# Adding gated expert rows to the output with indirect DMA, quad by quad, in place of a last combining stage

## The edit

Each row now carries a third extra column, GAP, the difference of its token's two logits. When a quad is loaded, VectorE and ScalarE make from it `slope = tanh(±gap/2)`, and the quad's result, halved with its bias, is multiplied by `1 + slope`, which is the gate. The attention's result is stored to the output as soon as it is made. GpSimd adds a quad's rows to the output by indirect DMAs with an add, and before a quad's four adds it waits until those of the quad before have landed, and at the first quad of a phase until the phase's tokens are stored. Rows of batches 8 and on are sent between the quads, four issues at a time, instead of two batches at a time. `y_dram` and the last stage are gone; the end waits for the scatters.

```diff
             def scatter_out(q):
-                pool.wait_ge(dest_made, q + 1)
+                if q < 0:
+                    return
+                pool.wait_ge(slope_set, q + 1)
                 pool.wait_ge(y_copied, q + 1)
+                batches, first_quad, _ = PHASES[phase_of(q)]
+                if q == first_quad:
+                    for j in range(PHASES[phase_of(q) - 1][0] if q else 0, batches):
+                        pool.wait_ge(stored[j], 16)
+                if q:
+                    pool.wait_ge(scattered[(q - 1) % YS], 16 * TILES * ((q - 1) // YS + 1))
                 for t in range(TILES):
                     pool.indirect_dma_start(
-                        y_dram, bass.IndirectOffsetOnAxis(ap=dest[:, q % DESTS, t:t + 1], axis=0),
-                        y_sb[:, q % YS, t, :], None).then_inc(scattered[q % YS], 16)
-
-            out_next = 0
+                        out_rows, bass.IndirectOffsetOnAxis(ap=dest[:, q % DESTS, t:t + 1], axis=0),
+                        y_sb[:, q % YS, t, :], None, bounds_check=T - 1, oob_is_err=False, compute_op=ALU.add
+                    ).then_inc(scattered[q % YS], 16)
+
+            def scatter_rows(j, graphs):
+                for g in graphs:
+                    for k in range(K):
+                        pool.indirect_dma_start(
+                            rows_dram, bass.IndirectOffsetOnAxis(ap=row_i[:, k, j * G + g:j * G + g + 1], axis=0),
+                            pay[:, j % SLOTS, g, :], None).then_inc(sent[j % SLOTS], 16)
+
+            def due(t):
+
+                return [j for j in range(ZONE - 5, NB) if j + (7 if j < NB - 2 else 6) == t]
...
-                while iterations(t) and n is None and out_next <= iterations(t)[0] - 2:
-                    scatter_out(out_next)
-                    out_next += 1
-            for q in range(out_next, NQ):
+                if t >= ZONE:
+
+                    for half in range(2):
+                        scatter_out(iterations(t)[half] - 3)
+                        for j in due(t):
+                            pool.wait_ge(placed, next(n for n, (_, end) in enumerate(GROUPS) if j < end) + 1)
+                            pool.wait_ge(normed2, j + 1)
+                            pool.wait_ge(token_set, j + 1)
+                            scatter_rows(j, range(half * G // 2, (half + 1) * G // 2))
+            for q in range(AFTER - 3, NQ):
                 scatter_out(q)
-
-            for j in range(NB):
-                pool.wait_ge(first_added, j + 1)
-                pool.wait_ge(y1_gated, j + 1)
-                pool.tensor_tensor(some(x_all, j), some(x_all, j), y_in[:, j % AHEAD, :, 1], ALU.add).then_inc(both_added, 1)
+                for j in due(STEPS) if q == AFTER - 3 else []:
+                    pool.wait_ge(placed, len(GROUPS))
+                    pool.wait_ge(normed2, NB)
+                    pool.wait_ge(token_set, NB)
+                    scatter_rows(j, range(G))
...
                         last = act.activation(pay[:, j % SLOTS, g, 0:D], x_all[:, j * G + g, :], ACT.Identity,
                                               bias=back[:, (j + 3) % 2, 1, g:g + 1], scale=rstd[:, (j + 3) % 2, 1, g:g + 1])
                     last.then_inc(normed2, 1)
+                    act.wait_ge(x2_done, j + 1)
+                    act.dma_start(out_dram[j], some(x_all, j)).then_inc(stored[j], 16)
...
+            def find_slope(q):
+                act.wait_ge(slope_set, q + 1)
+                wait(act, y_copied, q - 3)
+                act.activation(slope[:, q % 4], turn_of[:, q % 2], ACT.Tanh).then_inc(slope_made, 1)
...
-            for j in range(NB):
-                act.wait_ge(y_rows_in[j % AHEAD], j // AHEAD * 16 + 16)
-                for g in range(G):
-
-                    last = act.activation(y_in[:, j % AHEAD, g, 1], y_in[:, j % AHEAD, g, 1], ACT.Copy,
-                                          bias=-1.0, scale=gate[:, 1, j * G + g:j * G + g + 1])
-                last.then_inc(y1_gated, 1)
+                find_slope(i)
...
             def find_dest(q):
+
                 s = q % LOADS
                 dve.wait_ge(xg_in[s], q // LOADS * 16 + 16)
                 wait(dve, scattered[(q - DESTS) % YS], 16 * TILES * ((q - DESTS) // YS + 1))
-                dve.scalar_tensor_tensor(dest[:, q % DESTS], xg[:, s, :, SECOND], expert[:, q:q + 1], xg[:, s, :, TOKEN],
-                                         ALU.is_equal, ALU.add).then_inc(dest_made, 1)
+                dve.tensor_scalar(side[:, q % 2], xg[:, s, :, SECOND], expert[:, q:q + 1], -0.5, ALU.is_equal, ALU.add
+                                  ).then_inc(side_made, 1)
+                dve.tensor_copy(dest[:, q % DESTS], xg[:, s, :, TOKEN])
+                dve.wait_ge(side_made, q + 1)
+                wait(dve, slope_made, q - 1)
+                dve.tensor_tensor(turn_of[:, q % 2], side[:, q % 2], xg[:, s, :, GAP], ALU.mult).then_inc(slope_set, 1)
...
-                dve.tensor_copy(flat(y_sb[:, q % YS]), bank[4][:]).then_inc(y_copied, 1)
+                dve.wait_ge(slope_made, q + 1)
+
+                dve.scalar_tensor_tensor(y_sb[:, q % YS], slope[:, q % 4].unsqueeze(2).to_broadcast([P, TILES, D]), 1.0,
+                                         bank[4][:].rearrange("p (t d) -> p t d", t=TILES), ALU.add, ALU.mult).then_inc(y_copied, 1)
```

More of the change, by code:

```diff
@@ L48, in gat_moe @@
     LOADED = [(0, 1)] + [(q, min(q + 4, NQ)) for q in range(1, NQ, 4)]
-    ROW = D + 2
-    TOKEN, SECOND = D, D + 1
+    ROW = D + 3
+    TOKEN, SECOND, GAP = D, D + 1, D + 2
     assert N == P and D == P and NB % 2 == 0 and H % P == 0 and E * C + E <= P
@@ L65, in gat_moe @@
         w_dram = nc.dram_tensor("w_dram", (E, P, 2, H), F32, kind="Internal").ap()
-        y_dram = nc.dram_tensor("y_dram", (K * T + (E + E) * QUAD, D), F32, kind="Internal").ap()
-        y_load = y_dram[0:K * T, :].rearrange("(b n r) d -> b n (r d)", n=N, r=G * K)
+        out_rows = out.rearrange("b n d -> (b n) d")
         bank = [ctx.enter_context(nc.psum_tensor(f"bank{i}", [P, 512], F32)) for i in range(8)]
@@ L150, in gat_moe @@
         token = sb("token", [P, B])
[L151 to L158, removed]
+        pad = sb("pad", [P, TILES, ROW])
         NR = -(-NQ // 4) * 4
@@ L177, in gat_moe @@
         dest = sb("dest", [P, DESTS, TILES], I32)
+        side = sb("side", [P, 2, TILES])
+        turn_of = sb("turn_of", [P, 2, TILES])
+        slope = sb("slope", [P, 4, TILES])
         yT = sb("yT", [P, 2, QUAD])
@@ L189, in gat_moe @@
             sem("made"), sem("ident_made"), sem("tables_made"), sem("bias_done"), sem("bias_copied"))
-        pad_step, spare_out, pad_made, pads_out = sem("pad_step"), sem("spare_out"), sem("pad_made"), sem("pads_out")
+        pad_step, spare_out, pads_out = sem("pad_step"), sem("spare_out"), sem("pads_out")
         a_summed, wT_done, wT_copied, ws_done, ws_copied = (
@@ L208, in gat_moe @@
         experts_known = sem("experts_known")
-        gap_exp, gates_made = sem("gap_exp"), sem("gates_made")
+        stored = [sem(f"stored{j}") for j in range(NB)]
+        side_made, slope_set, slope_made = sem("side_made"), sem("slope_set"), sem("slope_made")
         xg_in = [sem(f"xg_in{i}") for i in range(LOADS)]
-        dest_made = sem("dest_made")
         gT_done, gT_high, gT_low = sem("gT_done"), sem("gT_high"), sem("gT_low")
@@ L215, in gat_moe @@
         scattered = [sem(f"scattered{i}") for i in range(YS)]
-        y_rows_in = [sem(f"y_rows_in{i}") for i in range(AHEAD)]
-        y1_gated, first_added, both_added = sem("y1_gated"), sem("first_added"), sem("both_added")
-        out_sent = [sem(f"out_sent{i}") for i in range(AHEAD)]
         HEAD, SOFT = 3, 10
@@ L298, in _ @@
                 if t == 2:
-                    sp.wait_ge(pad_step, 3)
-                    sp.dma_start(rows_dram[E * REGION:E * REGION + SPARE * QUAD, :].rearrange("(e p t) c -> p e (t c)", p=P, t=TILES),
-                                 pad[:, 0:SPARE].rearrange("p e t c -> p e (t c)")).then_inc(spare_out, 16)
+                    sp.wait_ge(pad_step, 2)
+                    for e in range(SPARE):
+                        at = E * REGION + e * QUAD
+                        sp.dma_start(rows_dram[at:at + QUAD, :].rearrange("(p t) c -> p (t c)", t=TILES),
+                                     pad[:].rearrange("p t c -> p (t c)")).then_inc(spare_out, 16)
             start_at = [sp.alloc_register(f"row_at{i}") for i in range(9)]
@@ L310, in _ @@
                 if i == PHASES[-1][1] - 1:
-                    sp.wait_ge(pad_made, 1)
                     sp.wait_ge(experts_known, len(PHASES))
@@ L318, in _ @@
                         sp.dma_start(rows_dram[bass.ds(at, QUAD), :].rearrange("(p t) c -> p (t c)", t=TILES),
-                                     pad[:, e].rearrange("p t c -> p (t c)")).then_inc(pads_out, 16)
+                                     pad[:].rearrange("p t c -> p (t c)")).then_inc(pads_out, 16)
                 if i == first_quad:
@@ L325, in _ @@
```

(65 more changed lines are left out.)

## What the kernel has to compute

```python
# x, adj: (64, 128, 128); W: (128, 128); E = 8 experts, H = 512, top 2
x = x + gat(layernorm(x), adj, W, a)          # attention over each graph, then elu
n = layernorm(x)
top_w, top_i = top_k(n @ Wg + bg, 2)          # per token, 8192 tokens
w_dense = sum(one_hot(top_i, 8) * softmax(top_w)[..., None])
out = 0
for e in range(8):
    h = gelu(n @ W1[e] + b1[e])
    out = out + w_dense[:, e:e+1] * (h @ W2[e] + b2[e])
x = x + out
```

## Baseline

| what | before |
|---|---|
| time, median of 3 runs (lowest to highest) | 539.78 us (539.64 to 543.41) |
| profiled execution: time, span | 540.88 us, 539.1 us |
| PE busy | 399.5 us (74%) |
| POOL busy | 318.5 us (59%) |
| ACT busy | 298.2 us (55%) |
| DVE busy | 293.6 us (54%) |
| scatters to `y_dram` (L397, 156 of them) | 151.4 us busy, 970 ns each |
| row scatters to `rows_dram` (L425, 128 of them) | 126.1 us busy, 985 ns each |

### One profiled run, no edit

The page is one execution under the profiler, slowest core; times in us unless marked ns, Lnnn a source line. Parts: engine busy times, 40 slices in busy tenths (PEclk is TensorE's granted clock), DMA queues, the critical chain, the costliest instruction groups (busy, mean ns, idle before and its releaser), DMA issues.

```text
span 539.1 us, 7675 instructions
## 1 busy us (share of the span) xinstructions
PE 399.5 (74%) x1726; PEld 280.4 (52%) x1726; DVE 293.6 (54%) x1161; ACT 298.2 (55%) x627; POOL 318.5 (59%) x352
## 2 busy tenths in 40 slices
PE   1547665666569889899999899899999999990000
PEld 1446554556546556566666555566666666650000
DVE  4376777767665777648657722223333333221795
ACT  2579775756576867857764333344444444430553
POOL 5021267667474057747777777777777755555454
PEclk9977766665679999999999979899999999996555
DMA  7644432524383234634655548765667665411997
GB/s 213 205 146 148 118 118 82 173 86 136 109 284 100 93 115 140 198 104 134 186 180 181 168 133 271 239 192 196 194 200 211 205 197 188 145 34 52 320 364 243
DMA packets 73756, 91.66 MB, mean 170 GB/s; under 512 B 8456, under 2 KB 53168, under 8 KB 73712
## 3 DMA queue, kind: packets, MB, share of 16 engines
q1 hardware_dynamic: 64624, 72.42, 43.3%
q0 software_dynamic: 9088, 18.76, 10.2%
HBM read 60.02 MB, written 31.13 MB: 169 GB/s over the span
## 4 chain that ended last, share of the span: by engine, by line
PE 52%; DVE 15%; ACT 11%; issue 7%; DMA 7%; POOL 5%; SPq 2%; ACTq 0%; POOLq 0%; DVEq 0%
PE bank L1095 21%; PE bank L1084 6%; PE bank L1087 5%; PE bank L1086 5%; DMA y_buf<-y_dram 4%; PE bank L1068 3%; ACT xn L479 3%; POOL rows_dram L425 3%; PE bank L1105 3%; ACT att L523 3%; PE bank L1003 2%; DVE x_all L953 2%; PE bank L1013 2%; DMA xg<-rows_dram 2%; DVE member L635 1%
## 5 line engine op out<-in xcount | busy, mean ns | idle before, releaser
L397 POOL DMA_INDIRECT y_dram<-y_sb,dest x156 | 151.4, 970 | 62.7 <-issue 45.5
L425 POOL DMA_INDIRECT rows_dram<-pay,row_i x128 | 126.1, 985 | 83.9 <-DVE pay L662 47.0
L1095 PE MATMUL bank<-act_h,w_now 128*128 128x512 f32 x312 | 156.5, 605 | 5.1 <-DVE yT L899 5.1
L556 ACT ACTIVATE act_h<-bank,b_cols 128x512 f32<-128x512 f32 x156 | 106.2, 686 | 97.0 <-PE bank L1087 96.2
L1084 PE MATMUL bank<-xT_hi,w_now 128*128 128x512 f32 x156 | 81.3, 521 | 1.5 <-issue 0.8
L1095 PEld LDWEIGHTS bank<-act_h,w_now 128*128 128x128 f32 x312 | 58.4, 192 | 35.6 <-issue 19.1
L881 DVE TENSOR_TENSOR xT_lo<-bank,xT_hi 128x512 fp32r<-128x512 f32 x39 | 26.9, 689 | 73.6 <-ACT xT_hi L546 73.5
L1086 PE MATMUL bank<-xT_lo,w_now 128*128 128x512 f32 x156 | 63.0, 404 | 0.9 <-DVE xT_lo L881 0.9
L1087 PE MATMUL bank<-xT_hi,w_now 128*128 128x512 f32 x156 | 63.0, 404 | 0.0
L899 DVE TENSOR_SCALAR yT<-bank,b_cols 128x512 f32<-128x512 f32 x39 | 29.3, 750 | 51.0 <-PE bank L1095 48.9
L907 DVE COPY y_sb<-bank 128x512 f32<-128x512 f32 x39 | 26.9, 690 | 33.8 <-PE bank L1105 29.8
(11 more groups left out here) (148 smaller groups left out, 673.4 us busy)
## 6 DMA issues: line engine op xcount, KB each, us to landing
w_now<-w_dram SPq DMA_DIRECT2D x39, 512.0 KB, 4.8
xg<-rows_dram SPq DMA_DIRECT2D x39, 260.0 KB, 3.5
w_now<-in_L_ffn_W_dram SPq DMA_DIRECT2D x39, 256.0 KB, 3.0
y_buf<-y_dram SPq DMA_DIRECT2D x16, 512.0 KB, 5.1
x_all<-in_x_dram SPq DMA_DIRECT2D x16, 256.0 KB, 4.4
adj_ring<-in_adj_dram SPq DMA_DIRECT2D x16, 256.0 KB, 3.8
w_dram<-y_sb SPq DMA_DIRECT2D x8, 512.0 KB, 3.9
out_dram<-x_all SPq DMA_DIRECT2D x16, 256.0 KB, 5.4
```

What stands on the lines that cost most here:

```text
L397: pool.indirect_dma_start(y_dram, bass.IndirectOffsetOnAxis(ap=dest[:, q % DESTS, t:t + 1], axis=0), y_sb[:, q % YS, t, :], None).then_inc ...
L425: pool.indirect_dma_start(rows_dram, bass.IndirectOffsetOnAxis(ap=row_i[:, k, j * G + g:j * G + g + 1], axis=0), pay[:, j % SLOTS, g, :], ...
L556: act.activation(act_h[:, i % 2, c], bank[5 + c % 2][:], ACT.Gelu, bias=column(b1_cols, which_expert, c)).then_inc(gelu_done, 1)
L1095: pe.matmul(bank[7][:], w2_now[:, q % WS, c * P:(c + 1) * P], act_h[:, q % 2, c], start=c == 0, stop=c == C - 1).then_inc(out_done, 1)
```

## Measured

The kernel now needs 19.1% more time.

| what | before | after |
|---|---|---|
| time, median of 4 runs (lowest to highest) | 539.83 us (539.64 to 543.41) | 644.95 us (639.92 to 646.41) |
| span of the profiled execution | 539.1 us | 637.9 us |
| one indirect DMA of a quad's rows, issue on GpSimd | 970 ns | 1560 ns |
| packets on the software queue | 9088 | 26560 |

The ratio is 1.1906 (95% interval 1.1854 to 1.1957): the kernel is 19% slower, outside the forecast range.

A forecast was written before the change was run, and what follows sets the result against it. GpSimd's serial adds were to bound the end: quads 0 to 13 and all rows out at 353 us, plus 25 late quads of 8.1 us (3.8 + 3.6 + 0.7), giving 556 us, range 526 to 588.

The forecast's parts named there:

- The direction and the place: End of the quads: the end passes from TensorE to GpSimd, 8.1 us per quad against 7.11; slower by over 1% had 0.67.
- row issues hide the wait: While rows are still being sent, four row issues (5.1 us) between two quads were to hide the wait for landed adds.
- the size of an add's issue: GpSimd's late quads: each add was to take 1.27 us from issue to issue, three steps making 3.8 us per quad.
- a restart: GpSimd's late quads: 0.7 us from the end of a wait to the first issue of the next quad.
- The landing: Late quads: a quad's fourth add lands 3.6 us after its issue, an estimate from the plain write's median of 3.3.
- Eight y buffers hold the lag: Late quads: eight y buffers were to hold GpSimd's growing lag behind TensorE, about one microsecond per quad.
- The late rows: Rows reach the late phases some 30 to 40 us later, stalling TensorE in the middle, inside GpSimd's 353 us.
- the 42 us of the removed stage: Kernel's end: the last stage ran 42 us past the last scatter, from 496.9 to 539.1 us; the change removes this.

## Review

### Why the prediction was wrong

The change took the kernel from 539.83 to 644.95 us. The main cause is that the quads' adds are serial on GpSimd, each quad's waiting until those of the quad before have landed, and that each add is a longer instruction than the write that it replaced: 1.85 us from issue to issue against 1.27. A late quad (14 to 38, with no row scatters in between) therefore cost 10.4 us where TensorE needs 7.11. It takes both, as the four kernels with the two parts in and out show (one execution each for 566.49 and 538.45, four for the others):

| scatters of a quad | waits for the quad before | waits for the quad two before |
|---|---|---|
| add (long issue) | 644.95 us (the change) | 566.49 us |
| plain write (short issue) | 538.45 us | 529.11 us |

Without the add the wait costs 9 us, and with it 78; without the wait the add costs 37 us, and with it 106. The reason is TensorE's pace. Plain writes with the wait took 7.4 us a late quad and adds without it 7.4, each only a little above TensorE's 7.11; together they took 10.4, and that excess counts in every late quad. The longer issue also costs time ahead of the late quads, with or without the wait: they began at 374.3 us with add and wait, 373.3 with the add alone, 345.6 with the wait alone and 347.9 with neither. So 25 of the 37 us, and 29 of the 106, stand there.

Point by point:

- *The direction and the place were right.* The forecast said that the wait between quads passes the end from TensorE to GpSimd. In the changed kernel TensorE has no matmul left after 560 us, and GpSimd issues its last add at 630.0. That row issues hide the wait ahead of the late quads held too: without it they began 1 us sooner.
- *The step that failed is the size of an add's issue.* The forecast priced a late quad as three steps from issue to issue, the landing of the fourth add and a restart: 3.8 + 3.6 + 0.7 = 8.1 us. For the steps it took 1.27 us, the spacing of the plain scatters in the kernel before, and raised only the landing for the add. The spacing was 1.85 us. That is 3 x 0.58 = 1.7 us a quad over 25 late quads, 44 us. Ahead of them the same term let the late quads begin at 353 us, where they began at 374.3, 21 us later. The add alone cost 29 us there; with plain writes and the same wait they began at 345.6, 7 us sooner than forecast. Together 44 and 21 are 65 of the 82 us between the forecast 556 and the span of 637.9.
- *The landing was nearly right, in part by luck.* It was put at 3.6 us from the issue, from the 3.3 of the plain writes in the kernel before and a little for the add; all adds had a median of 3.4, with one of 9.1. But the 3.3 came from a kernel in which most quads' writes stand back to back. With plain writes and the wait between quads the median was 2.7, and the add lies 0.7 above that, about as much as the 0.58 us by which its issue, from whose start the landing counts, is longer. What remains of the 82 us, about 17, is some 12 for landings and restarts above the estimate, and some 5 from the last landing to the end of the span (637.9 less the last issue at 630.0 and a landing of 2.7), for which the forecast had no term.
- *"Eight y buffers hold the lag" was wrong.* At 10.4 against 7.11 us the lag grew to eight quads, and VectorE waited 21.9 us for a buffer. That is off the path: GpSimd was late already.
- *The late rows were judged rightly as hidden, but are not free.* With both the add and the wait away the kernel ended at 529.11 us and not near 505, because TensorE got quad 17 some 22 us and its last quad 24 us later than in the kernel before. In the change itself this is covered by GpSimd.
- *The bounds check is cleared.* The adds also check their indices against the number of tokens, which the old scatters did not. With the check left out and the add kept the kernel took 643.38 us, and an add's issue 1558 ns against 1560.

What goes with the longer issue in the traces is the number of packets: 144 for an add of 128 rows, 32 for a plain scatter of 128 rows (26560 against 9088 on the queue in all). That the packets make the issue long was not tested separately. The Trainium skill, in "DMA: Bandwidth & Descriptors", section "The descriptor swizzle", counts nine write descriptors per engine on 16 engines for a 1 MiB transfer to 128 partitions. That makes 144, the number of packets that the traces show for an add, though here the 128 rows go from SBUF to DRAM and the traces count packets and not descriptors; the plain scatter's 32 is not told there.

The wait cannot simply be dropped. The Trainium skill, in "DMA: Bandwidth & Descriptors", section "Rules for kernel authors", says that an accumulating DMA reads its destination and writes it later, that another write which lands in between is lost, and that one should wait for the earlier DMA's semaphore. No run here shows a lost sum: the runs without the wait put neighbouring quads into different tensors.

### What to carry to other kernels

Before a plain indirect write becomes an indirect add, price the add's own issue, not that of the write: here 1.85 us against 1.27 from one to the next. If the adds must also be ordered, a round costs the steps from issue to issue but one, a landing and a restart, and that sum has to stay below the period of the engine that leads; at 9.7 to 10.4 us against 7.11 the kernel gave back the 42 us of the removed stage and lost 105 more. Two costs that alone are small may be large together, here 9 and 37 us alone and 116 together, so vary both together before blaming either.

### What the runs showed of the hardware that was not expected

- An indirect DMA of 128 rows of 512 bytes with an add took GpSimd 1.55 us of issue, and 0.97 without the add, on the same rows with the same indices and bounds check; its packets rose from 32 to 144.
- A bounds check on the indices made no difference to the issue (1558 ns without, 1560 with).
- A plain indirect write landed 2.1 us after its issue at the least and 2.7 in the median in the change without its add, below the 3.3 of the kernel before. The median went with how close the quads stand: 2.7 with a wait between quads and 3.3 (the kernel before) and 3.2 (the change without add and wait) without one; for adds 3.4 with it and 3.9 without.
